# Adding four key groups while attention outputs are turned back: a 128x32 stack of identities in place of a transpose and a reduction

## The edit

The four transposes of a head's `otT` become ordinary matmuls. The weights are the same 128x128 blocks of `otT`; the moving operand is `fold`, 128x32, four 32x32 identities on top of each other, which VectorE makes once from `ident` before the passes. Each product puts 32 columns to PSUM instead of 128, with the groups added already. VectorE then copies 17 of each 32 columns to `osum`, where it reduced over the four groups before.

```diff
+        fold = sb("fold", [P, 32])
...
                     since(pe, p, "oT_copied", 2 * i + s + 1)
                     since(pe, p, "summed", 2 * i + s)
+                    pe.wait_ge(sg("fold"), 1)
                     for q in range(QT):
-                        m = pe.transpose(ps[7][:, q * P:q * P + P], otT[:, q * P:q * P + P], ident[:])
+                        m = mm(ps[7][:, q * 32:q * 32 + 32], otT[:, q * P:q * P + P], fold[:], True, True)
                     m.then_inc(sg("o_ready"), 1)
...
+            dve.tensor_reduce(fold[:], ident[:].rearrange("p (g d) -> p d g", g=4), AX, ALU.add).then_inc(sg("fold"), 1)
...
                 def finish(p, i, s):
                     since(dve, p, "o_ready", 2 * i + s + 1)
-                    o4 = ps[7].rearrange("p (t g d) -> p t d g", t=QT, g=4)
-                    dve.tensor_reduce(osum[:, :, bass.ds(i * 2 + s, 1), :].rearrange("p t o d -> p t (o d)"),
-                                      o4[:, :, 0:HD + 1, :], AX, ALU.add).then_inc(sg("summed"), 1)
+                    dve.tensor_copy(osum[:, :, bass.ds(i * 2 + s, 1), :].rearrange("p t o d -> p t (o d)"),
+                                    ps[7][:, 0:P].rearrange("p (t d) -> p t d", t=QT)[:, :, 0:HD + 1])\
+                        .then_inc(sg("summed"), 1)
```

## What the kernel has to compute

```python
scores = jnp.einsum('bhqd,bhkd->bhqk', qh, kh) / np.sqrt(hd)
scores = scores + attn_mask                      # or the causal mask
attn = jax.nn.softmax(scores, axis=-1)
out = jnp.einsum('bhqk,bhkd->bhqd', attn, vh)
...
x = _layernorm(x + _L0_xattn_ref(x, ctx_1024, ...))
x = _layernorm(x + _L0_ffn_ref(x, ...))
x = _layernorm(x + _L1_attn_ref(x, ...))
```

## Baseline

| | us |
|---|---|
| median of 3 runs (lowest to highest) | 968.32 (966.98 to 968.8) |
| the profiled execution | 965.59 |
| its span | 963.8 |
| TensorE busy in matmuls | 761.4 (79%) |
| TensorE busy in weight loads | 485.5 (50%) |
| VectorE busy | 698.9 (73%) |
| ScalarE busy | 463.2 (48%) |
| GpSimd busy | 268.7 (28%) |

### Its profile

How to read it: one execution, slowest core, us unless ns; L and a number is a source line. 1 busy time by engine, 2 the same in 40 slices (tenths; PEclk the granted TensorE clock), 3 DMA queues, 4 the chain that set the end, 5 groups by cost and what they waited for, 6 DMA issues and landing times.

```text
span 963.8 us, 13756 instructions
## 1 busy us (share of the span) xinstructions
PE 761.4 (79%) x4334; PEld 485.5 (50%) x4334; DVE 698.9 (73%) x1378; ACT 463.2 (48%) x797; POOL 268.7 (28%) x245
## 2 busy tenths in 40 slices
PE   5687787689999888999987961497999988999370
PEld 2556555345555555555553431364555545677160
DVE  4999997678888798888848478855888864234225
ACT  0111121268888776888832363026888862222320
POOL 0633623714554700530004185310000000000304
PEclk9899998799999999999997985699999999999775
DMA  8110110621011640111020002447211100000323
GB/s 306 56 44 1 44 34 28 225 80 36 29 34 37 231 137 25 37 37 37 13 88 0 1 0 87 137 144 247 89 58 53 56 9 1 1 1 1 118 90 98
DMA packets 52405, 66.25 MB, mean 69 GB/s; under 512 B 4036, under 2 KB 44196, under 8 KB 51844
## 3 DMA queue, kind: packets, MB, share of 16 engines
q1 hardware_dynamic: 51584, 63.54, 20.1%
q0 software_dynamic: 768, 2.10, 0.7%
q10 hardware_dynamic: 4, 0.00, 0.0%
HBM read 42.56 MB, written 19.92 MB: 65 GB/s over the span
## 4 chain that ended last, share of the span: by engine, by line
PE 53%; DVE 25%; ACT 10%; issue 6%; DMA 2%; POOL 2%; SPq 2%; ACTq 0%; DVEq 0%; POOLq 0%
PE psum L567 36%; PE psum L775 14%; DVE R L244 4%; ACT R L1143 4%; DVE R L1376 4%; DVE R L252 3%; ACT R L1028 3%; DVE small L1564 2%; PE psum L797 2%; DVE R L1628 1%; DVE R L1613 1%; DVE X L1350 1%; DVE stats L1343 1%; SPq L452 1%; DVE X L1338 1%
## 5 line engine op out<-in xcount | busy, mean ns | idle before, releaser
L1143 ACT ACTIVATE R<-R,negm 128x1024 f32<-128x1024 f32 (+4 forms) x256 | 213.4, 852 | 29.9 <-DVE negm L1487 14.6
L775 PE MATMUL psum<-ident_s,R 128*128 128x128 f32 x1344 | 192.6, 276 | 29.5 <-ACT R L1028 14.7
L1028 ACT ACTIVATE R<-psum 128x512 f32<-128x512 f32 (+3 forms) x275 | 140.6, 516 | 124.3 <-PE psum L567 92.9
L775 PEld LDWEIGHTS psum<-ident_s,R 128*128 128x128 f32 x1344 | 156.7, 142 | 76.5 <-ACT R L1143 46.6
L1497 DVE COPY R<-psum 128x512 f32<-128x512 f32 (+1 forms) x192 | 122.9, 640 | 3.6 <-PE psum L775 3.4
L567 PE MATMUL psum<-qks 96*128 96x512 bf16 (+3 forms) x384 | 116.2, 359 | 6.7 <-DMA qks<-k_parts 3.3
L1885 POOL COPY vst<-R 128x128 f32<-128x128 f32 (+2 forms) x64 | 18.1, 285 | 304.3 <-PE psum L567 242.1
L567 PE MATMUL psum<-R,vst 128*32 128x512 f32 x768 | 102.1, 604 | 0.0
L1487 DVE CUSTOM_DVE_ANT_0 R<-psum,R 128x1024 f32<-128x1024 f32 x64 | 77.9, 1220 | 19.1 <-issue 11.5
L567 PE MATMUL psum<-R 128*128 128x128 f32 (+2 forms) x448 | 82.8, 340 | 1.0 <-ACT R L1028 0.9
L567 PEld LDWEIGHTS psum<-qks 96*128 96x128 bf16 x384 | 32.6, 98 | 85.3 <-DVE negm L1487 51.7
(11 more groups left out here) (271 smaller groups left out, 1214.9 us busy)
## 6 DMA issues: line engine op xcount, KB each, us to landing
qks<-q_parts SPq DMA_DIRECT2D x64, 96.0 KB
qks<-k_parts SPq DMA_DIRECT2D x32, 192.0 KB
R<-in_ctxT SPq DMA_DIRECT2D x2, 2048.0 KB, 7.7
R<-in_W SPq DMA_DIRECT2D x2, 2048.0 KB, 11.1
qks<-k_parts SPq DMA_DIRECT2D x32, 96.0 KB
q_parts<-R SPq DMA_DIRECT2D x7, 384.0 KB, 2.6
R<-in_attn_mask SPq DMA_DIRECT2D x1, 2048.0 KB, 9.0
R<-in_ctx SPq DMA_DIRECT2D x1, 2048.0 KB, 8.3
```

The lines of the kernel that those rows point to most:

```text
L775: m = pe.transpose(ps[bank][:, k * P:k * P + P], prob_of(p, j)[:, (k0 + k) * P:(k0 + k) * P + P], ident[:])
L1028: return act.activation(o, i, ACT.Copy)
L1143: act.activation(prob_of(p, j)[:, 0:w], tneg[j % 4][:, 0:w], ACT.Exp, bias=negm[:, j % 4:j % 4 + 1], scale=-1.0).then_inc(sg("exped"), 1)
```

## On the chip

Change in run time: +1.0%.

| | before | after |
|---|---|---|
| median of 4 runs, us | 968.56 (966.98 to 970.63) | 979.38 (975.41 to 981.34) |
| ratio | | 1.0105, 95% interval 1.0066 to 1.0144 |
| span of the profile, us | 963.8 | 973.6 |
| TensorE busy in matmuls, us | 761.4 | 780.6 |
| TensorE busy in weight loads, us | 485.5 | 513.2 |

The kernel became about 10 us slower (6 to 14 us by the interval). VectorE gave up 13.5 us of work and TensorE took on 19.2 us.

What follows compares the result with a forecast made beforehand. The prediction took TensorE, the fuller engine with the longer stay in the chain of waits, to count most. About 3 us in the full passes plus 6 us in the causal ones gave about +9 us: 977 us, range 965 to 988.

Steps and rivals of the forecast that it cites:

- the direction: Whole kernel: slower, chance 0.73; faster 0.17, within 0.2% 0.1.
- the size: Whole kernel: about +9 us, 977 us, range 965 to 988.
- the main term: TensorE, turning back each head: four products 0.9 us against about 0.45 us for four transposes, 0.45 us more per head.
- the full passes absorb most: Full passes: extra work mostly fits TensorE's 0.73 us idle per head; 0 to 0.2 us per head, about 3 us.
- the causal passes expose at least 0.2 us per head, 6 us: Causal passes: idle about 0.26 us per head, so at least 0.2 of the 0.45 us is exposed, 6 us.
- VectorE's saving helps the full passes: Full passes: VectorE's copy replaces its reduction, 0.2 us less per head, which helps hold the loss to about 3 us.
- The two misplaced terms: Full and causal passes: losses of about 3 us and 6 us, 32 heads each.

## Looking back

### Why the prediction was right in the total and wrong in where the time goes

- **Right: the direction, the size and the main term.** 977 us was predicted and 979.38 us measured, against 968.56 us before. The predicted cause was that a float32 product on TensorE leaves two records, each bound by its 128 weight columns, so that the four products that turn a head's outputs back cost 0.9 us against 0.45 us for the four transposes. Measured: 0.82 against 0.44 us, 0.38 us more per head instead of 0.45. With the whole 128-column identity as the moving operand four products took 0.90 us and the kernel 983.72 us, so the width of the moving operand hardly counts. A float32 transpose loads 128 weight columns too and takes 0.11 us with its one record, and the products take 0.10 us for each of their two: what doubled is the number of records. In bfloat16, with one record each, four products took 0.10 us, with 0.11 us more on the transposes behind them, and the kernel 957.42 us (0.9889 of before); this run rounds the attention outputs. It changes the number of records and the weight load together, so that the weight load is what bounds a record is argued from the trace (eight loads in one unbroken row of 0.97 us) and not shown by a run.

- **The main cause, stated outright:** in the full passes the added 0.38 us on TensorE lengthens every head by 0.38 us (8.59 to 8.97 us per head in the steady loop), 32 x 0.38 = 12 us, since those products stand inside a serial loop and outside the stretch in which TensorE waits. With the change in the full passes alone the kernel took 977.67 us against 967.93 us (ratio 1.0125); with it in the causal passes alone 968.61 us (ratio 1.0013, interval 0.9987 to 1.0040). With the same products moved, in the full passes, to the place where TensorE waited, it took 968.72 us (ratio 1.0014).

- **Wrong: the full passes absorb most.** The prediction set the extra work against TensorE's mean idle time, 0.73 us per head, and let it fit in, for about 3 us of loss. The full passes lost 11.4 us, from the first to the last row extreme. The idle time is a hand-off: TensorE's products with the values end, ScalarE copies them to `otT`, takes an exponential and copies a tile of transposes out of PSUM, one after the other, and only then can TensorE's next transposes start. From the start of the first copy to these transposes it is 2.27 us before and 2.26 us after. The turning back stands behind them, so it put off the next such stretch and didn't shorten its wait. Moved into the stretch, between the first tile's transposes and the second's, it filled the wait and the time per head fell to 8.41 us.

- **Wrong: the causal passes expose at least 0.2 us per head, 6 us.** They exposed nothing that could be measured (968.61 us against 967.93 us). A mean idle time of 0.26 us per head was set against the 0.45 us. Here the turning back stands inside such a stretch, beside ScalarE's exponentials, and right behind it the weight loads waited 0.39 us for them; the extra work was 0.38 us. In 85 us of the causal passes TensorE's busy time went from 78.86 to 83.98 us with the time per head unchanged at 3.57 us. With 0.46 us more (the products with the 128-column identity) it did grow, to 3.65 us. So the slack was real and just used up.

- **Wrong: VectorE's saving helps the full passes.** Its size was right: 226 ns instead of 438, with 0.22 us estimated. It returned nothing: with VectorE's short copy and the old transposes (the sums over three of the four key groups left out) the kernel took 969.09 us against 967.93 us (0.9992 to 1.0044), at the same 8.59 us per head. VectorE was busy for 87% of the time there but not in the loop.

- The two misplaced terms nearly cancel: 3 + 6 us predicted, 12 + 0 us found. That the total was hit so closely is luck; the cost of the products was foreseen, and where it shows was not.

- The Trainium skill, on the page "TensorE: Matmul & The Clock Gate", section "LDWEIGHTS (loading the stationary operand)", gives the columns of the weights divided by 1.2 as the nanoseconds of a load; worked out from it, the estimate for 128 columns is 107 ns. Here eight records in 0.82 us are 103 ns from one to the next, which is near it, but a load record of these products lasts 193 ns, and the measured length stands.

- The Trainium skill, on the same page, section "Weight-path perf modes — Fast Weight Load (FWL) and DoubleRow", has the fast weight load on when the number of weights is 128 and the type is not FP32. The mean loads of 97 ns in bfloat16 and 193 ns in float32 for 128 columns agree in direction; no run here shows that mode by itself.

### What to carry to other kernels

Idle time on an engine is slack only for work that stands between the cause of the wait and its end. Before adding work, follow the wait back, over all the operations that the other engine does in a row, to the instruction that starts it. Here both waits go back to TensorE's own products with the values: work placed between these and the wait's end was free up to the length of the wait (0.39 us in the causal passes), and work placed outside was paid in full (0.38 us per head in the full passes). The mean idle time of a stretch, 0.73 and 0.26 us per head, told neither. And a transpose turned into an ordinary float32 product with a narrow moving operand is not cheaper by its width (0.82 us with 32 columns, 0.90 us with 128, and 0.44 us for the transposes): count records, and don't trade them for a shorter operation on an engine that is off the loop.

### What was not expected of the hardware

- A float32 product of 128 weight columns took 0.205 us with 32 moving columns and 0.225 us with 128 (0.82 and 0.90 us for four), a transpose of the same block 0.11 us.
- In the kernel with the products moved, TensorE was busy all the time and then waited 4.9 us for a DMA at the change of pass; its granted clock was 0.83 in that stretch and 0.50 in the next 4 us, the lower of its two levels (1.2 GHz). The length of the wait alone doesn't tell: in the kernel before, with a wait of 3.3 us at the same place, the clock stayed at 1.00 (2.4 GHz), and in the changed kernel, with 2.5 us, it was 0.89 and then 0.68. A better order can so lose part of its gain at the next change of stage.
- The stretch around the change of pass varies by some microseconds between kernels that do the same work there: the full passes of the kernel with the change in the causal ones alone took 281.8 us from the first to the last row extreme, against 277.9 us before, at the same 8.59 us per head. TensorE waited 3.8 us for the DMA there, and the clock in the 4 us behind it was 0.50. The time per head in the steady loop repeats to 0.01 us; the total of one trace does not.
